# Recurrent stage of a fused block: unscaled slots in the scores, and two lanes half a pass apart in one fixed order

**Profiler page.** The page is one execution under the profiler, slowest core; times in us unless marked ns, Lnnn a source line. Parts: engine busy times, 40 slices in busy tenths (PEclk is TensorE's granted clock), DMA queues, the critical chain, the costliest instruction groups (busy, mean ns, idle before and its releaser), DMA issues.

```text
span 1290.3 us, 17664 instructions
## 1 busy us (share of the span) xinstructions
PE 1109.4 (86%) x5864; PEld 889.6 (69%) x5864; DVE 725.5 (56%) x1840; ACT 384.5 (30%) x705; POOL 374.5 (29%) x312
## 2 busy tenths in 40 slices
PE   7899899898766557899999989997999759999991
PEld 5468575685656554678787867876878349998990
DVE  5576735757444444564655654663364646666665
ACT  3131221312123323323333244332342123333330
POOL 2423162231535531001010110033101455444710
PEclk9999999999988888799999988998999879999996
DMA  9001050000376734100000000001000685555416
GB/s 329 1 0 34 1 183 32 1 1 4 131 211 167 204 108 154 43 1 1 1 1 1 2 1 1 1 24 45 1 1 1 204 261 174 150 156 176 124 54 212
DMA packets 90852, 102.92 MB, mean 80 GB/s; under 512 B 18337, under 2 KB 75937, under 8 KB 90657
## 3 DMA queue, kind: packets, MB, share of 16 engines
q1 hardware_dynamic: 65920, 59.85, 15.4%
q0 software_dynamic: 20240, 36.72, 9.3%
q10 hardware_dynamic: 4624, 5.51, 1.2%
HBM read 73.31 MB, written 28.74 MB: 79 GB/s over the span
## 4 chain that ended last, share of the span: by engine, by line
PE 50%; another core or an unknown queue 13%; DVE 13%; issue 8%; DMA 6%; ACT 5%; SPq 4%; POOL 1%; DVEq 1%; POOLq 0%
PE PS L217 12%; PE PS L219 11%; PE PS L218 11%; PE PS L1738 6%; DMA results<-y,place_of 3%; PE PS L1626 2%; PE PS L1598 2%; PE PS L1517 1%; PE PS L1708 1%; DVE hs L614 1%; PE PS L1511 1%; DVE act L629 1%; POOL rstd L862 1%; DVE st L1120 1%
## 5 line engine op out<-in xcount | busy, mean ns | idle before, releaser
L862 POOL TENSOR_TENSOR rstd<-ve,minus_half 128x4 f32<-128x4 f32 x40 | 40.8, 1019 | 387.0 <-DVE ve L1127 218.3
L561 POOL DMA_INDIRECT results<-y,place_of x80 | 78.4, 980 | 186.5 <-DVE y L650 111.1
L1517 PE MATMUL PS<-ones_bf 128*128 128x512 bf16 x310 | 87.3, 432 | 18.2 <-DMA routed<-S,dest 15.1
L217 PE MATMUL PS<-xt,split 128*128 128x256 f32 x312 | 91.3, 293 | 9.3 <-issue 6.2
L218 PE MATMUL PS<-xt,split 128*128 128x256 f32 x312 | 90.2, 289 | 0.0
L219 PE MATMUL PS<-xt,split 128*128 128x256 f32 x312 | 90.0, 289 | 0.0
L1738 PE MATMUL PS<-VP,HB 128*128 128x257 f32 x384 | 85.8, 382 | 1.7 <-DVE VP L1441 1.6
L1738 PEld LDWEIGHTS PS<-VP,HB 128*128 128x128 f32 x384 | 72.4, 190 | 14.3 <-DVE VP L1441 4.2
L217 PE MATMUL PS<-split,hs 128*128 128x256 f32 x184 | 58.7, 319 | 24.8 <-DVE hs L614 18.6
L869 POOL DMA_INDIRECT routed<-S,dest x64 | 65.2, 1019 | 39.9 <-DVE dest L1212 21.6
L593 ACT ACTIVATE act<-PS,colv 128x256 f32<-128x256 f32 x84 | 39.9, 475 | 121.4 <-PE PS L219 110.9
(11 more groups left out here) (339 smaller groups left out, 2969.8 us busy)
## 6 DMA issues: line engine op xcount, KB each, us to landing
xg<-routed SPq DMA_DIRECT2D x42, 256.0 KB
HB<-results SPq DMA_DIRECT2D x16, 512.0 KB, 5.6
routed<-blank SPq DMA_DIRECT2D x20, 264.0 KB
raw<-gate_w SPq DMA_DIRECT2D x8, 512.0 KB
raw<-up_w SPq DMA_DIRECT2D x8, 512.0 KB
raw<-down_w SPq DMA_DIRECT2D x8, 512.0 KB
split<-m_w POOLq DMA_DIRECT2D x12, 256.0 KB, 3.3
split<-gate_w POOLq DMA_DIRECT2D x6, 512.0 KB
```

What stands on the lines that cost most here:

```text
L217: pe.matmul(out_, a[1], b[0], start=first, stop=False)
L561: pool.indirect_dma_start(out=results[m], out_offset=bass.IndirectOffsetOnAxis(ap=place_of[:, a:a + 1], axis=0), in_=w.y[:, a], in_offset= ...
L862: pool.tensor_tensor(rstd[h][:], ve[h][:], minus_half[:], ALU.pow).then_inc(sem(name), 1)
L1517: pe.matmul(free.rearrange("p (a b) -> p a b", b=P), ones_bf[:], ones_bf[:].unsqueeze(1).to_broadcast([P, TT, P]), start=True, stop=True)
```

**Timings so far.**

| | us |
|---|---|
| median of the runs | 1284.08 |
| profiled execution, its own time | 1292.08 |
| its span | 1290.3 |
| TensorE busy (matmul) | 1109.4 (86%) |
| VectorE busy | 725.5 (56%) |
| ScalarE busy | 384.5 (30%) |
| GpSimd busy | 374.5 (29%) |
| mean granted TensorE clock | 0.939 |

**Computes.**

```
Pn = rmsnorm(P, input_norm_w);  k_proj = Pn @ Wk.T;  v_proj = Pn @ Wv.T
for _ in range(3):
    sn = rmsnorm(slots, slot_norm_w)
    scores = einsum('bkd,bmd->bkm', sn @ Wq.T, k_proj) / 16
    attn = softmax(scores, axis=-2)                       # over the slots
    attn = attn / (sum(attn, axis=-1) + 1e-6)
    slots = gru_cell(einsum('bkm,bmd->bkd', attn, v_proj), slots, ...)
x = x + tanh(g) * slots
```

**Change tried.** The scores are taken from the split slots themselves (`HTS`), so the stages that scale the slots and split them again (`sn`, `snlo`) are gone. The spread roots, times -1/16, are copied to SBUF (`rs`); VectorE multiplies each score tile by them and takes the minimum over the slots; the exponential reads the product with scale -1. The lists of stages become a head and one list that is walked once for each half pass: an item without a mark belongs to the lane that starts a pass, "-" to the one a half pass behind, "=" to one two half passes behind, and "6:final0" is done at half pass 6 alone. The seams (last residual, routing of finished batches, context and slots of the next) are placed in that list, the routing is cut into smaller steps, and some banks move. `spin` is called at the first half pass and at the routing of the last batches only. The high and low parts of context and keys are both taken from PSUM, without a full copy in SBUF, and TensorE and the other engines put the end of the first mixture behind the product of Wq and Wk.

```
 ORDER_C = {
-    "pe": ("ctxT0 ctxT1 kk0 kk1 slotT0 slotT1 ss0 rsb0",
-           "scoreA0 ss1 scoreB0 rsb1 upd0 scoreA1 uT0 scoreB1 ha0 ra0 na0 za0 upd1 hb0 rb0 uT1 nb0 zb0 "
-           "ha1 ra1 na1 +ss0 !final0 za1 hb1 +rsb0 rb1 nb1 !xnT0 zb1", ...
+    "pe": ("ctxT0 ctxT1 gt0 wih0 kk0 kk1",
+           "0:slotT0 6:ctxT2 7:ctxT3 8:xnT0 9:xnT1 -ha 6:final0 7:final1 6:kk2 7:kk3 6:slotT2 7:slotT3 -ra 8:logits0 9:logits1 "
+           "12:final2 ss -na 8:lt0 9:lt1 rsb scores -za -hb 12:xnT2 0:slotT1 upd -rb uT -nb 12:logits2 9:rank0 10:rank1 -zb 12:lt2 "
+           "13:final3 13:xnT3 13:rank2 13:logits3 13:lt3 13:rank3"),
+    "act": ("ctxT0 ctxT1 gt0 wih0 kk0 kk1",
+            "=zb 0:slotT0 6:ctxT2 7:ctxT3 8:xnT0 9:xnT1 -ha 6:kk2 7:kk3 6:slotT2 7:slotT3 sq hi -ra 8:lt0 9:lt1 rs -na expA expB "
+            "8:exp0 9:exp1 -za -hb 12:xnT2 0:slotT1 -rb uT -nb 12:lt2 13:exp2 13:xnT3 13:lt3 13:exp3"),
-    "dve": ("ctxT0 ctxT1 kk0 kk1 combine0 slots0 combine1 slots1 slotT0 ve0 slotT1 sn0 snlo0", ...
+    "dve": ("ctxT0 ctxT1 gt0 combine0 slotsA0 kk0 slotsB0 wih0",
+            "=zb 0:slotT0 0:kk1 6:ctxT2 7:ctxT3 6:stats0 7:stats1 8:xnT0 9:xnT1 12:stats2 6:kk2 7:kk3 6:final0 7:final1 "
+            "6:slotT2 7:slotT3 lo ve 0:combine1 -ga 8:chooseA0 9:chooseA1 12:final2 maxA maxB vp 0:slotsA1 0:slotsB1 0:combine2 -za "
+            "12:xnT2 1:combine3 2:ctx2 3:ctx3 4:slotsA2 4:slotsB2 5:slotsA3 5:slotsB3 8:chooseB0 9:chooseC0 9:chooseB1 10:placeB0 "
+            "10:chooseC1 11:placeB1 upd 0:slotT1 -gb uT 9:placeA0 10:placeA1 13:stats3 13:final3 13:chooseA2 13:chooseB2 13:chooseC2 "
+            "13:xnT3 13:placeA2 13:placeB2 13:chooseA3 13:chooseB3 13:chooseC3 13:placeA3 13:placeB3"),
...
+            for k in range(2 * ITERS * PAIRS + 2):
+                for item in half.split():
...
+                    q = k - {"-": 1, "=": 2}.get(item[0], 0)
+                    if 0 <= q < 2 * ITERS * PAIRS:
+                        yield item.lstrip("-="), 2 * (q // (2 * ITERS)) + q % 2, q % 2, q // 2 % ITERS, q
...  ScalarE
-                elif stage == "sn":
-                    act.wait_ge(sem("sn"), q + 1)
-                    act.activation(RT[h][:, 0], S0[h][:], ACT.Copy).then_inc(sem("sn_hi"), 1)
+                elif stage == "rs":
+                    act.wait_ge(sem("rsb_ps"), q + 1)
+                    act.activation(root_rows(h), bank(h, 3), ACT.Copy, scale=-1.0 / 16).then_inc(sem("root_rows"), 1)
...
-                        act.activation(HB[h][:, j], bank(h, j), ACT.Exp, bias=SM[h][:, 1, j:j + 1], scale=1.0 / 16,
+                        act.activation(HB[h][:, j], HB[h][:, j], ACT.Exp, bias=SM[h][:, 1, j:j + 1], scale=-1.0,
                                        accum_out=SM[h][:, 2, j:j + 1]).then_inc(sem("sexp"), 1)
...  VectorE
-                elif stage == "sn":
...
-                    dve.tensor_tensor(S0[h][:], HT[h][:], bank(h, 3).unsqueeze(1).to_broadcast([P, C, T]), ALU.mult).then_inc(sem("sn"), 1)
-                elif stage == "snlo":
-                    dve.wait_ge(sem("sn_hi"), q + 1)
-                    dve.tensor_tensor(RT[h][:, 1], S0[h][:], RT[h][:, 0].bitcast(F32), ALU.subtract).then_inc(sem("sn_lo"), 1)
                 elif stage in ("maxA", "maxB"):
...
+                    dve.wait_ge(sem("root_rows"), q + 1)
                     for j in (0, 1) if stage == "maxA" else (2, 3):
                         dve.wait_ge(sem("score_ps"), TT * q + j + 1)
-                        step(dve.tensor_reduce(SM[h][:, 0, j:j + 1], bank(h, j), AX, ALU.max))
-                        chained()
-                        dve.tensor_scalar(SM[h][:, 1, j:j + 1], SM[h][:, 0, j:j + 1], -1.0 / 16, None, ALU.mult).then_inc(sem("smax"), 1)
+                        step(dve.tensor_tensor(HB[h][:, j], bank(h, j), root_rows(h), ALU.mult))
+                    for j in (0, 1) if stage == "maxA" else (2, 3):
+                        dve.wait_ge(sem("dve_step"), k[0] - 1 + j % 2)
+                        dve.tensor_reduce(SM[h][:, 1, j:j + 1], HB[h][:, j], AX, ALU.min).then_inc(sem("smax"), 1)
...  TensorE
-                elif stage in ("scoreA", "scoreB"):
...
-                            ins = product(pe, bank(h, j), parts(KK[h], c, slice(j * P, (j + 1) * P)), parts(RT[h], c), c == 0, c == C - 1)
+                elif stage == "scores":
...
+                    pe.wait_ge(sem(f"slot_lo{h}"), split_count(n, it))
+                    for j in range(TT):
+                        if j == TT - 1:
+                            pe.wait_ge(sem("root_rows"), q + 1)
+                        for c in range(C):
+                            ins = product(pe, bank(h, j), parts(KK[h], c, slice(j * P, (j + 1) * P)), parts(HTS[h], c), c == 0, c == C - 1)
                         ins.then_inc(sem("score_ps"), 1)
```

More of the change, by code:

```diff
@@ L303, in wih_sums, with token_logits, xn_bank, slot_bank @@
             return PS[:, 2 + 4 * c, :], PS[:, 3, c * D:(c + 1) * D]
-        def token_logits(m, h):
-            return bank(h, 1 + 2 * m)[:, 2 * TT * E:3 * TT * E]
+        def token_logits(m, n, h):
+            return bank(h, 3 if m == 1 and n >= 2 else 1)[:, 2 * TT * E:3 * TT * E]
         def token_ranks(m, n, h):
-            return bank(0, n)[:, 0:TT * E] if m == 1 and n < 2 else bank(h, 1 + 2 * m)[:, 0:TT * E]
+            return bank(h, (2 if n < 2 else 3) if m == 1 else 1)[:, 0:TT * E]
+        def xn_bank(m, n):
+            return 0 if m == 1 and n < 2 else 2
+        def slot_bank(n):
+            return 0 if n < 2 else 2
+        def root_rows(h):
+            return S0[h][:, 0]
         def squares(h):
@@ L347, in stages_c @@
         def stages_c(engine):
[L349 to L366, removed]
-            for item in before.split():
[L369 to L375, removed]
+            before, half = ORDER_C[engine]
+            for item in before.split():
+                n = int(item[-1])
+                yield item[:-1], n, n % 2, 0, n
+            for k in range(2 * ITERS * PAIRS + 2):
+                for item in half.split():
+                    if ":" in item:
+                        when, item = item.split(":")
+                        n = int(item[-1])
+                        if k == int(when):
+                            yield item[:-1], n, n % 2, 0, k
+                        continue
+                    q = k - {"-": 1, "=": 2}.get(item[0], 0)
+                    if 0 <= q < 2 * ITERS * PAIRS:
+                        yield item.lstrip("-="), 2 * (q // (2 * ITERS)) + q % 2, q % 2, q // 2 % ITERS, q
         def hidden_of(stage):
@@ L431, in counted, with moe_end @@
             eng.wait_ge(sem(f"m{m}_table"), 1)
-        def moe_end(eng, m, total):
-            for name, value in (("xg", 16 * (total + 1)), ("turned", total + 1), ("xhi", total + 1), ("xlo", total + 1),
+        def moe_end(eng, m, total, only=()):
+            ends = (("xg", 16 * (total + 1)), ("turned", total + 1), ("xhi", total + 1), ("xlo", total + 1),
                                 ("down", total), ("places", 16 * (total + 2)), ("y", 2 * total + 1), ("yout0", 16 * (total + 1)),
-                                ("yout1", 16 * (total + 1))):
+                    ("yout1", 16 * (total + 1)))
+            for name, value in ends:
+                if only and name not in only:
+                    continue
                 eng.wait_ge(sem(f"m{m}_{name}"), value)
@@ L862, in power, with scatter @@
                 pool.tensor_tensor(rstd[h][:], ve[h][:], minus_half[:], ALU.pow).then_inc(sem(name), 1)
-            def scatter(m, n, h):
+            def scatter(m, n, h, tiles_of=range(TT)):
                 pool.wait_ge(sem("dest"), m * B + n + 1)
-                for j in range(TT):
+                for j in tiles_of:
                     for kk in range(2):
@@ L929, in _ @@
             for stage, n, h, it, q in stages_c("pool"):
-                if stage in ("slots", "ctx"):
+                if stage in ("slotsA", "ctx"):
                     power(h)
@@ L945, in _ @@
                             weights_hi(pool, 1, e)
-                elif stage == "scatter":
-                    scatter(1, n, h)
+                elif stage in ("scatA", "scatB"):
+                    scatter(1, n, h, (0, 1) if stage == "scatA" else (2, 3))
             pool.wait_ge(sem("m1_lo"), 1)
@@ L1024, in _ @@
             act.wait_ge(sem("m0_table"), 1)
[L1025 to L1034, removed]
@@ L1035, in _ @@
-            for stage, n, h, it, q in stages_c("act"):
-                if stage == "ctxT":
+            groups = moe_act(act, 0)
+            for stage, n, h, it, q in stages_c("act"):
+                if stage == "gt":
+                    after(act, "gt_ps")
+                    once(act.activation(GT[:, 0], PS[:, 7, :].rearrange("p (c o) -> p c o", c=C), ACT.Copy), "gt_hi")
+                    moe_end(act, 0, groups)
+                elif stage == "wih":
+                    after(act, "wih_ps")
+                    for c in range(C):
```

(168 more changed lines are left out.)

54 lines of the change are left out of this document (25 added, 29 removed), and 27 rows, old and new, of the table ORDER_C.

**Effect.** New time over old: 0.9721, so faster.

The changed kernel takes 1249.32 us (median of 4 runs, 1240.82 to 1254.5) against 1285.8 us of the kernel before in the same runs (4 runs, 1277.89 to 1287.84): ratio 0.9721, 95% interval 0.965 to 0.9792. The profiled execution of the changed kernel spans 1252.7 us, that of before 1290.3 us, 37.6 us apart; both profiled executions lie above the medians of their kernels (own times 1254.5 and 1292.08 us).

What follows compares the result with a forecast made beforehand. TensorE was taken to set the pace in the recurrent stage. Terms -24 - 23 - 22 + 31 + 6 gave -32 us, rounded up to -38: 1246 us, 8 in 10 between 1226 and 1268.

Steps and rivals of the forecast that it cites:

- TensorE sets the pace; what can be won is the time in which it does nothing useful: Recurrent stage: TensorE runs without a gap at full granted clock where it has work; fillers, idle or slow-clock time and head are winnable.
- The fillers cost 24 us, which the change gives back: Between 540 and 980 us TensorE spends 23.8 us on 90 filler matmuls, all but a few dropped; -24 us.
- Idle time and lower clock at the change of pairs, 23 us: TensorE idles 5.3, 3.2 and 7.7 us at 740:780, 780:800, 880:900; lower clocks cost some 7 us more; about 23 us.
- Combining first and scoring unscaled slots bring 22 us in the head: Head: first slots turned only at 517.0 us, scores 20.9 us later; combining before key splits and unscaled scores save about 22 us.
- Each half pass waits 2.6 us, 31 us in all: Path behind last score (about 5.5 us against some 4 us of gates), root and update's split lose 2.6 us in 12 half passes.
- Routing work crowds VectorE, 6 us: Routing work of the first pair crowds VectorE, adding 6 us.
- The tail keeps its length: Behind the last slots, the table and scatter keep their order and length.
- The way to the other side: Every half pass waits about 6 us and TensorE's clock falls: some 75 us back, about 1292 us; slower by over 1% 0.04.
- the step to -38: Whole kernel: the summed -32 us was rounded up to -38, since part of the half-pass waits would overlap.

**Why the prediction was right in its total and wrong in its terms.**

The time forecast was 1246 us, between 1226 and 1268, and the kernel takes 1249.3. Main cause: the two halves of the change need each other. With everything of the change but the new scores (half-pass order, scores from scaled slots) the kernel took 1312.0 us, and still 1285.5 us with its longest waits filled by matmuls that hold the clock up; with the scores alone (old order, unscaled slots) it took 1294.8 us, with neither 1283 to 1286 us, with both 1249.3 us. The half-pass order lets one lane's gates cover the other lane's steps between squares, scores and update, provided these steps are short enough: the old chain of scaling, copying and splitting leaves TensorE waiting 3.7 us ahead of every lane's scores, the new scores none. The new scores in turn add a VectorE pass over each score tile, ahead of the update and of its split, which the old order leaves in the open (TensorE idle 30.7 us from the first to the last gates against 20.1 before) and the new one covers (10.4 us).

Point by point:

- *TensorE sets the pace; what can be won is the time in which it does nothing useful.* Held. From the first to the last gates the changed kernel saves 18.8 us, although the second lane's first squares, roots and scores (1.7 + 0.9 + 5.6 us of TensorE by the starts in its timeline, 8.2 us) have moved into this stretch. Fillers there fell from 18.2 to 1.0 us and idle time by 9.8 us; 17.2 + 9.8 - 8.2 = 18.8 us.
- *The fillers cost 24 us, which the change gives back.* This step failed as it was put. With the 90 fillers simply taken out, the kernel before took 1282.0 us against 1283.4, ratio 1.0018 (0.9983 to 1.0053): from the first to the last gates 18.2 us of fillers were gone, but idle time grew by 9.5 us and the other matmuls took 7.7 us longer. So the fillers cost nothing net: half of them stood in waits, and without them TensorE's useful work ran slower. Their time comes back in the changed kernel because there the idle time falls too, from 20.1 to 10.4 us.
- *Idle time and lower clock at the change of pairs, 23 us.* Right for the idle time, not shown for the clock. Of the 16.2 us of idle time that the step counted, some 4 us of waits are left where the changed kernel's lanes change pairs. The 7 us for the clock are not to be found: the granted clock of the stage rose from 0.96 to 0.98, but stretches of 0.83 and 0.84 stand at the change of pairs, and the sum in the point above closes without a term for the clock.
- *Combining first and scoring unscaled slots bring 22 us in the head.* Too much. From the first mixture's last copy to the first gates the traces differ by 22.8 us, but 8.2 us of that is the work that moved behind the first gates, and about 6 us is a lower clock in the one profiled execution of before (the same code took 49.25 us at 0.90 in the kernel without fillers, 55.04 at 0.77 there). Of the 8.6 us that are left, TensorE gains 4.0 by starting earlier, as the change moved its wait for the first mixture's rows behind other work, which the step did not count. What it did not see either: with one lane ahead, TensorE waits 9.0 us for the second lane's slots, which VectorE prepares behind the first lane's scores. That combining first matters is borne out: with the combine put back behind both key splits the kernel took 1255.0 us, 5.7 more, with overlapping intervals, and in its trace the way from that last copy to the first gates is 8.6 us longer.
- *Each half pass waits 2.6 us, 31 us in all.* The mechanism was right and the size was off by a factor of six. The update waited 2.9 us in 11 half passes, the root 1.6, the update's split 0.8: 5.3 us. The path behind the last score takes 4.4 us, not 5.5, and the gates between cover 4.1. How close that is was shown by taking 1.4 us of gates out of there: the waits grew to 17.9 us and the kernel to 1262.0 us.
- *Routing work crowds VectorE, 6 us.* About right in size: two waits of 1.6 us for the splits of the second pair's first slots and one of 1.8 us for the normalised rows of a finished batch, 5 us. The cause holds in part: each of the two splits stood 0.8 us behind VectorE's normalising of a finished batch, and the rest of these waits is their own chain.
- *The tail keeps its length.* Held: 46.1 and 45.4 us.
- *The way to the other side* (a wait in every half pass, with the clock falling after it) is what the new order with the old scores does: 3.7 us eleven times, a clock of 0.93, 1312.0 us. It needed the old chain.

So it is luck in good part that the total came out: two errors met. The waits were taken 26 us too large; with them at the 5.3 us that were measured, the same sum would have said -58 us, where the medians differ by 36.5. The head, the clock and the fillers were credited with some 21 us that were not theirs. The sum as it stood said -32 us, and the step to -38, for waits that overlap, has no run behind it.

What stays open: how the remaining gain splits between the body of a half pass and the seams between the pairs; no run put the old seams into the new order, none put the old chain of scaling and splitting elsewhere in the new order, and none took back the moved end of the first mixture alone (TensorE starts 4.0 us earlier by the traces; what that is worth is not shown).

**What to carry to other kernels.**

When two chains share one engine, an order that staggers them pays only if each chain's off-engine steps fit under the work placed there; compare both in time, step by step, before changing either, because a shorter chain in the wrong order, or a better order over a long chain, can both be slower than what was there. Do not book filler matmuls as cost: ask what TensorE would do in their place, and take them out once as a test. A path that is just covered, like the 4.4 us here under 4.1 us of gates, is worth a test from the other side, since 1.4 us of cover less cost 12.7 us.

**What the runs showed of the hardware.**

The cost of a repeated wait can exceed the wait. In the kernel with the new order and the old scores, which leaves TensorE idle for 3.7 us ahead of each lane's scores, the granted clock from the first to the last gates was 0.93 instead of 0.98, and matmuls took 0.63 instead of 0.39 us for 2.7 to 6.1 us behind each wait; TensorE's busy time in this stage was 23.0 us longer than in the changed kernel, for the same work. 16 filler matmuls in each of those waits brought the clock to 0.99 and the kernel from 1312.0 to 1285.5 us. The Trainium skill, "TensorE: Matmul & The Clock Gate", section "HAM oscillation — how this bites in real kernels", tells of a kernel that loses time because idle gaps between bursts of matmuls send the clock back to its lower level; the 3.7 us waits agree with it.

The length of the wait alone did not decide here. Eleven waits of 1.6 us ahead of the updates, made by moving 1.4 us of gates away, left TensorE's busy time in the stage at 408.5 us, as in the changed kernel. Two waits of the same length at the change of pairs of the changed kernel, each followed by the sums of squares (16 matmuls with one column), stand where the clock was 0.83 and 0.84: the sums took 3.0 and 3.1 us, where they take 1.84 us in a middle half pass, and the matmuls of 128x512 right behind them 0.63 instead of 0.39 us. Why these two and not the eleven is not shown.

```profile
728.56 3.02 PE L1730 MATMUL PS<-ones,S 128*128 128x1 f32 x16 [1.59 <-DVE HTS L1421]
```

In the old order the 90 fillers, in shorter waits, were worth as much as they cost (ratio without them 1.0018).

Executions also differ ahead of the change: the first mixture's last copy came at 470.25 us in one profile (the changed kernel with the combine put back behind the key splits) and at 483.47 in another (the changed kernel), with the same code up to there. Stretches between cuts are therefore compared here, not times from the start.
